# A depthwise 31x31 convolution with its block rows taken in pairs

## The edit

Output block rows are taken in pairs (0,1) and (2,3), of blocks T0 (same row), T1 and T-1 (neighbouring rows). In place of four products with T0, T1, T0, T-1 for the two rows of a pair and their two inputs, there are three: the summed filters T0+T-1 and T0+T1 ("both") on one row each, and T0 on the difference of the two rows ("diff"). The third result is added to one row and subtracted from the other. The neighbours outside the pair are still taken by themselves ("across").

The summed filter is made once for all channels and written to DRAM beside the padded one, and each channel loads, splits and keeps both. GpSimd makes the difference of the block rows; ScalarE and VectorE split it. ScalarE copies the inner product out of PSUM, and VectorE adds and subtracts it before the transpose back. Input buffers go from 4 to 3, filter buffers from 3 to 2, PSUM buffers from 3 of two banks to 2 of three, the low part of the filter and the transposed output from 2 to 1. The product with the low filter now comes first. Several offsets between the engines' steps move. The diff is cut to what matters:

```diff
+GLEN = (2 * BR - 1) * PITCH + 5 * BC
+GWLEN = WLEN - BR * PITCH
...
-    XR, TR = 4, 3
+    XR, TR = 3, 2
+    ROW, COL, INNER = 0, 1, 2
...
-        zt = sb("zt", [P, 2, NYB * BR // QR, HW])
+        xd = sb("xd", [P, 2, 2 * NXB, BATCH])
+        xd_hi = sb("xd_hi", [P, 2, 2 * NXB, BATCH], F32R)
+        xd_lo = sb("xd_lo", [P, 2, 2 * NXB, BATCH], F32R)
+        inner = sb("inner", [P, 2 * NXB, BATCH])
+        zc = sb("zc", [P, 2 * NXB, 2, BATCH])
+        zt = sb("zt", [P, NYB * BR // QR, HW])
         toep = sb("toep", [P, TR, TLEN])
         toep_hi = sb("toep_hi", [P, 2, NDX * NDY * P], F32R)
-        toep_lo = sb("toep_lo", [P, 2, NDX * NDY * P], F32R)
+        toep_lo = sb("toep_lo", [P, NDX * NDY * P], F32R)
+        gtoep = sb("gtoep", [P, TR, GLEN])
+        gtoep_hi = sb("gtoep_hi", [P, 2, NDX * 2 * P], F32R)
+        gtoep_lo = sb("gtoep_lo", [P, NDX * 2 * P], F32R)
...
-        ps_conv = ctx.enter_context(nc.psum_tensor("ps_conv", [P, 3, 2, 512], F32))
+        ps_conv = ctx.enter_context(nc.psum_tensor("ps_conv", [P, 2, 3, 512], F32))
...
-            for k in range(-8, NCH + 3):
+            for k in range(-6, NCH + 2):
...
+            def load_filter(c):
+                if c >= TR:
+                    sp.wait_ge(t_split, c - TR + 1)
+                for pad, dst, n in ((wpad, toep, TLEN), (gpad, gtoep, GLEN)):
+                    src = pad[c:c + 1, :]
+                    src = bass.AP(src.tensor, src.offset, [[PITCH, BR], [1, BC], [1, n]])
+                    sp.dma_start(dst[:, c % TR, :], src).then_inc(t_loaded[c % TR], 16)
+
+            sp.dma_start(wst, weight.rearrange("c a h w -> c (a h w)")).then_inc(w_loaded, 16)
+            load_x(0)
+            sp.wait_ge(w_padded, 2)
+            sp.dma_start(wpad, wpd).then_inc(wpad_stored, 16)
+            sp.dma_start(gpad, gpd).then_inc(wpad_stored, 16)
             sp.dma_start(cst[:, :], const).then_inc(const_loaded, 16)
             sp.dma_start(biasb[:, :], conv_bias.rearrange("(a c) -> a c", a=1).broadcast_to((P, C))).then_inc(
                 const_loaded, 16)
+            sp.wait_ge(wpad_stored, 32)
+            for c in range(TR):
+                load_filter(c)
...
+                c = channel(k, 2)
+                if c is not None and c >= TR:
+                    load_filter(c)
+                g = group(k, -6)
+                if g is not None and g >= 1:
+                    load_x(g)
+                g = group(k, 3)
...
+                c = channel(k, 1)
+                if c is not None:
+                    pool.wait_ge(turned, c + 1)
+                    if c >= 2:
+                        pool.wait_ge(x_split, c - 1)
+                    rows = by_pair(xt[:, c % 2, :, :, :])
+                    pool.tensor_tensor(xd[:, c % 2, :, :], rows[:, :, 0, :], rows[:, :, 1, :],
+                                       ALU.subtract).then_inc(diffed, 1)
...
+                c = channel(k, -1)
+                if c is not None:
+                    act.wait_ge(conv_ps, c + 1)
+                    if c >= 1:
+                        act.wait_ge(combined, c)
+                    act.activation(inner[:, :, :], ps_conv[:, c % 2, INNER, 0:2 * NXB * BATCH].rearrange(
+                        "p (m n) -> p m n", n=BATCH), ACT.Copy).then_inc(evicted, 1)
...
-                    act.wait_ge(t_loaded[c % TR], 16 * (c // TR + 1))
+                    act.wait_ge(t_loaded[c % TR], 32 * (c // TR + 1))
                     if c >= 2:
                         act.wait_ge(conv_ps, c - 1)
-                    act.activation(by_block(toep_hi, c), blocks_of(toep[:, c % TR, :]), ACT.Copy).then_inc(t_high, 1)
+                    act.activation(by_block(toep_hi[:, c % 2, :]), blocks_of(toep[:, c % TR, :], TLEN, NDY),
+                                   ACT.Copy).then_inc(t_high, 1)
+                    act.activation(by_block(gtoep_hi[:, c % 2, :]), blocks_of(gtoep[:, c % TR, :], GLEN, 2),
+                                   ACT.Copy).then_inc(t_high, 1)
                     act.wait_ge(turned, c + 1)
                     act.activation(xt_hi[:, c % 2, :, :, :], xt[:, c % 2, :, :, :], ACT.Copy).then_inc(x_high, 1)
-                g = group(k, -5)
+                    act.wait_ge(diffed, c + 1)
+                    act.activation(xd_hi[:, c % 2, :, :], xd[:, c % 2, :, :], ACT.Copy).then_inc(d_high, 1)
+                g = group(k, -3)
+                if g is not None:
+                    act.wait_ge(var_done, g + 1)
+                    act.activation(mom[:, g % 2, 3:4], mom[:, g % 2, 2:3], ACT.Ln, bias=eps[:, :]).then_inc(log_done, 1)
+                    act.wait_ge(log_done, g + 1)
+                    act.activation(aff[:, g % 2, 0:1], mom[:, g % 2, 3:4], ACT.Exp, scale=-0.5).then_inc(std_done, 1)
+                g = group(k, -4)
                 if g is not None:
                     act.wait_ge(x_loaded[g % XR], 192 * (g // XR + 1))
                     if g >= 2:
                         act.wait_ge(moments, g - 1)
                     stats(xin[:, g % XR], [sums[:, g % 2, q:q + 1] for q in range(2)], sums_done)
-                g = group(k, -4)
-                if g is not None:
-                    act.wait_ge(var_done, g + 1)
-                    act.activation(mom[:, g % 2, 3:4], mom[:, g % 2, 2:3], ACT.Ln, bias=eps[:, :]).then_inc(log_done, 1)
-                    act.wait_ge(log_done, g + 1)
-                    act.activation(aff[:, g % 2, 0:1], mom[:, g % 2, 3:4], ACT.Exp, scale=-0.5).then_inc(std_done, 1)
...
+            dve.tensor_tensor(gpd, wpd[:, 0:GWLEN], wpd[:, BR * PITCH:BR * PITCH + GWLEN], ALU.add).then_inc(w_padded, 1)
...
+                c = channel(k, -1)
+                if c is not None:
+                    g, ch = divmod(c, GC)
+                    dve.wait_ge(conv_ps, c + 1)
+                    dve.wait_ge(evicted, c + 1)
+                    for t, op in ((ROW, ALU.add), (COL, ALU.subtract)):
+                        ins = dve.tensor_tensor(zc[:, :, t, :], ps_conv[:, c % 2, t, 0:2 * NXB * BATCH].rearrange(
+                            "p (m n) -> p m n", n=BATCH), inner[:, :, :], op)
+                    ins.then_inc(combined, 1)
+                    dve.wait_ge(combined, c + 1)
+                    dve.transpose(natural_blocks(zt[:, :, :].rearrange("p r w -> p (r w)")),
+                                  zc[:, :, :, :].rearrange("p m t n -> p (m t n)")).then_inc(turned_back, 1)
+                    if ch == 0 and g >= 2:
+                        dve.wait_ge(x1_stored[g % 2], 192 * (g // 2))
+                        dve.wait_ge(sums1_done, g - 1)
+                    dve.wait_ge(turned_back, c + 1)
+                    for r, y in ((slice(0, P), slice(0, NYB - 1)), (slice(0, HALF), slice(NYB - 1, NYB))):
+                        ins = dve.scalar_tensor_tensor(
+                            x1t[r, g % 2, ch, y, :], zt[r, y.start * QR:y.stop * QR, :].rearrange(
+                                "p (y r) w -> p y (r w)", r=QR), biasb[r, c:c + 1], xin[r, g % XR, ch, y, :],
+                            ALU.add, ALU.add)
+                    ins.then_inc(x1_done, 1)
                 c = channel(k, 1)
                 if c is not None:
-                    dve.wait_ge(x_high, c + 1)
-                    dve.tensor_tensor(xt_lo[:, c % 2, :, :, :], xt[:, c % 2, :, :, :],
-                                      xt_hi[:, c % 2, :, :, :].bitcast(F32), ALU.subtract).then_inc(x_split, 1)
-                c = channel(k, -1)
-                if c is not None:
-                    dve.wait_ge(conv_ps, c + 1)
-                    dve.transpose(natural_blocks(zt[:, c % 2, :, :].rearrange("p r w -> p (r w)")),
-                                  ps_conv[:, c % 3, :, 0:NXB * 2 * BATCH].rearrange("p h (b n) -> p b h n",
-                                                                                   b=NXB)).then_inc(turned_back, 1)
-                c = channel(k, 1)
-                if c is not None:
-                    dve.wait_ge(t_high, c + 1)
-                    dve.tensor_tensor(by_block(toep_lo, c), blocks_of(toep[:, c % TR, :]),
-                                      by_block(toep_hi, c).bitcast(F32), ALU.subtract).then_inc(t_split, 1)
-                g = group(k, -4)
+                    dve.wait_ge(t_high, 2 * c + 2)
+                    if c >= 1:
+                        dve.wait_ge(conv_lo, c)
+                    dve.tensor_tensor(by_block(toep_lo[:, :]), blocks_of(toep[:, c % TR, :], TLEN, NDY),
+                                      by_block(toep_hi[:, c % 2, :]).bitcast(F32), ALU.subtract)
+                    dve.tensor_tensor(by_block(gtoep_lo[:, :]), blocks_of(gtoep[:, c % TR, :], GLEN, 2),
+                                      by_block(gtoep_hi[:, c % 2, :]).bitcast(F32), ALU.subtract).then_inc(t_split, 1)
+                g = group(k, -3)
                 if g is not None:
...
+                    dve.wait_ge(x_high, c + 1)
+                    dve.tensor_tensor(xt_lo[:, c % 2, :, :, :], xt[:, c % 2, :, :, :],
```

(129 more changed lines are left out.)

## The program it belongs to

```python
def _L0_conv_ref(x, weight, bias_term):       # weight [96, 1, 31, 31]
    out = jax.lax.conv_general_dilated(x, weight, window_strides=(1, 1), padding=[(15, 15), (15, 15)],
        dimension_numbers=('NCHW', 'OIHW', 'NCHW'), feature_group_count=96)
    return out + bias_term[None, :, None, None]
...
x = x + _L0_conv_ref(_gn(x), L0_conv_weight, L0_conv_bias_term)
x = x + _L1_conv_ref(_gn(x), ...)             # shifted 7x7 windows, 12 heads, MLP of 384
return x
```

## Where the time went without the edit

| what | value |
|---|---|
| time, median of three runs | 5526.23 us |
| profiled execution, its own time | 5534.25 us |
| profiled execution, span | 5532.4 us |
| granted TensorE clock, mean | 0.975 |
| busy over the span: PE, DVE, ACT, POOL | 92%, 64%, 63%, 59% |
| HBM traffic | 409.02 MB read, 316.46 MB written |

### One profiled run, no edit

The page is one execution under the profiler, slowest core; times in us unless marked ns, Lnnn a source line. Parts: engine busy times, 40 slices in busy tenths (PEclk is TensorE's granted clock), DMA queues, the critical chain, the costliest instruction groups (busy, mean ns, idle before and its releaser), DMA issues.

```text
span 5532.4 us, 226904 instructions
## 1 busy us (share of the span) xinstructions
PE 5091.4 (92%) x96016; PEld 3962.3 (72%) x96016; DVE 3516.9 (64%) x5851; ACT 3512.6 (63%) x5398; POOL 3278.0 (59%) x4463
## 2 busy tenths in 40 slices
PE   7999999997899999999999999999999999999998
PEld 7999999996566666666666666666666666666665
DVE  4444444443577777777777777777777777777774
ACT  4444444443577777677677777767777777777775
POOL 1000000001577777777777777777777777777774
PEclk9999999998699999999999999999999999999996
DMA  6555455452666666666666666666666666666662
GB/s 164 125 126 136 123 142 127 125 129 56 135 138 141 141 141 137 142 138 136 143 138 139 140 142 139 138 142 139 139 138 142 138 137 144 139 141 139 142 141 49
DMA packets 1154820, 740.27 MB, mean 134 GB/s; under 512 B 452852, under 2 KB 1141076, under 8 KB 1153716
## 3 DMA queue, kind: packets, MB, share of 16 engines
q1 hardware_dynamic: 1153812, 725.76, 59.1%
HBM read 409.02 MB, written 316.46 MB: 131 GB/s over the span
## 4 chain that ended last, share of the span: by engine, by line
PE 45%; ACT 16%; issue 9%; DVE 6%; ACTq 0%; POOL 0%; DVEq 0%; POOLq 0%
PE ps_ring L1138 9%; PE ps_pv L1071 6%; ACT L818 6%; PE ps_ring L1008 4%; PE ps_xc L1113 4%; PE ps_t L1025 4%; PE ps_ring L1130 4%; ACT b_lg L775 3%; PE ps_s L1025 3%; ACT b_mid L803 3%; PE ps_ring L1010 3%; DVE b_h L921 3%; DVE b_rest L932 3%; PE ps_ring L1009 3%; ACT b_rstd L780 2%
## 5 line engine op out<-in xcount | busy, mean ns | idle before, releaser
L889 DVE TENSOR_REDUCE b_mx<-ps_s 113x12 f32<-113x588 f32 x1024 | 780.3, 762 | 154.0 <-PE ps_s L1025 153.5
L788 ACT ACTIVATE b_probs_t<-ps_t 128x588 f32<-128x588 f32 x1024 | 666.5, 651 | 324.2 <-PE ps_t L1025 324.1
L694 POOL TENSOR_TENSOR b_mid_lo<-b_mid,b_mid_hi 128x392 fp32r<-128x392 f32 x768 | 793.3, 1033 | 43.3
L225 POOL TENSOR_SCALAR xn<-xin,aff 128x2016 f32<-128x2016 f32 x64 | 93.3, 1468 | 1153.0 <-DVE aff L332 1153.0
L1071 PEld LDWEIGHTS ps_pv<-b_vd,b_probs_t 128*49 128x49 f32 x24576 | 615.1, 127 | 162.0 <-issue 153.0
L1071 PE MATMUL ps_pv<-b_vd,b_probs_t 128*49 128x18 f32 x24576 | 665.7, 200 | 0.0
L749 POOL TENSOR_TENSOR b_outs<-b_y,b_xs 96x392 f32<-96x392 f32 x256 | 316.9, 1238 | 446.8 <-DVE b_y L970 446.8
L775 ACT ACTIVATE b_lg<-ps_ring,b_cols 96x392 f32<-96x392 f32 x512 | 298.4, 583 | 382.9 <-PE ps_ring L1017 379.8
L803 ACT ACTIVATE b_mid<-ps_ring,b_cols 128x392 f32<-128x392 f32 x768 | 423.5, 585 | 134.5 <-PE ps_ring L1010 131.5
L927 DVE TENSOR_TENSOR b_sq_lo<-b_sq,b_sq_hi 96x392 fp32r<-96x392 f32 x256 | 288.8, 1128 | 334.2 <-ACT b_sq_hi L796 334.2
L291 DVE TENSOR_TENSOR xt_lo<-xt,xt_hi 128x896 fp32r<-128x896 f32 x96 | 104.9, 1093 | 601.7 <-ACT xt_hi L254 601.7
(11 more groups left out here) (134 smaller groups left out, 12205.7 us busy)
## 6 DMA issues: line engine op xcount, KB each, us to landing
stacked_qk<-b_planes SPq DMA_DIRECT2D x512, 220.5 KB, 2.9
b_q_st<-stacked_qk SPq DMA_DIRECT2D x512, 220.5 KB, 4.3
b_k_st<-stacked_qk SPq DMA_DIRECT2D x512, 220.5 KB, 5.6
toep<-filters_padded SPq DMA_DIRECT2D x96, 936.5 KB, 7.0
stacked_qk<-b_planes SPq DMA_DIRECT2D x512, 147.0 KB, 2.3
stacked_qk<-b_planes SPq DMA_DIRECT2D x512, 73.5 KB, 1.8
b_xs<-x_scratch SPq DMA_DIRECT2D x224, 147.0 KB, 2.8
out<-b_outs SPq DMA_DIRECT2D x224, 147.0 KB, 3.2
```

What stands on the lines that cost most here:

```text
L694: pool.tensor_tensor(mid_lo[:, m, :], mid[:, m, :], mid_hi[:, m, :].bitcast(F32), ALU.subtract).then_inc(S["mid_split"], 1)
L788: act.activation(pt[:, p, :].rearrange("k (e n) -> k e n", e=2), ps_t[:, :, 0:HPAIR * TOK], ACT.Exp, scale=float(DH) ** -0.5).then_inc(S[" ...
L889: dve.tensor_reduce(mx[0:rows_q, :].rearrange("q (e m p) -> q e m p", e=2, p=PAIRS)[:, :, :, p], ps_s[0:rows_q, :, 0:HPAIR * TOK].rearrang ...
```

## Forecast, written ahead of the run

TensorE was taken to bound the convolution at 11.2 us a channel, a ScalarE-VectorE loop raising this to 11.5 from 13.6: 201 us saved, some 5 given back, so 5330 us, range 5295 to 5410.

## Timing with the edit

Change in run time: -2.4%.

The changed kernel takes 5385.5 us (median of four runs, 5381.61 to 5403.44) against 5525.06 us for the kernel before (four runs). The ratio is 0.9755, 95% interval 0.9731 to 0.978: about 140 us faster.

A forecast was written before the change was run, and what follows sets the result against it.

The forecast's parts named there:

- TensorE bounds the convolution, and the new product takes 3.72 us: Convolution: TensorE busy all 900 us, 13.6 us a channel; each product 3.72 us in place of 4.50, three taking 11.2 us.
- The split behind it: Within a convolution product: ten long matmuls take 1.56 us, ten short 1.38; the new product is 2.34 + 1.38 us.
- VectorE at about 10 us a channel, ScalarE 2.4 us more: Convolution: added combinations, low summed filter and differences bring VectorE to about 10 us a channel; ScalarE gains about 2.4 us.
- A ring of moments, statistics and eviction of 34.3 us would cost a little more than TensorE's 33.8: ScalarE and VectorE loop: moments, statistics, eviction, two and three quarter VectorE steps, about 34.3 us for three channels.
- The larger filter load would hurt only if transfers kept to 134 GB/s, and this was doubted: Filter load grows from 936.5 KB to 1.56 MB; at 134 GB/s a channel needs 17.5 us, the kernel about 5900.
- Some 5 us given back at the start: At the convolution's start, some 5 us of the 201 us saved were expected to be lost.

## Review

### Why the prediction was right, and which step of it missed

The main cause of the outcome: TensorE's work per channel fell from three products of 4.50 us to three of 3.69, and a ring through the sync queue, 36.1 us for three channels, let through only part of that gain. The ring runs like this: VectorE's residual of one channel in three releases the next twelve input loads, the queue issues these and twelve stores, then the filter loads; they land, ScalarE works through the filter, the statistics and the inner product, and VectorE comes to the next such residual. TensorE needs 33.4 us for three channels. The kernel gained 140 us; with the stores moved one step later in the queue, and nothing else, it took 5311.82 us and gained some 220.

The time fell inside the stated range because the ring was only 0.9 us a channel above TensorE. Nothing in the prediction bounded it, so that is partly luck.

**TensorE bounds the convolution, and the new product takes 3.72 us.** Right: 3.69 measured, 11.1 us a channel. The split behind it was wrong, and its errors cancelled. I took the first ten matmuls of an old product as 1.56 us. That window ended while the tenth was in flight, as its count (x11, one of them the matmul ahead) could have told. In the kernel before, the groups by shape show the first of the next twenty, with 448 columns, in flight from 711.94 and not at 711.92. Cut there, the windows view gives:

```profile
710.23:711.94 1.71, 1.71 (x12) 1.68 (x12) 0.00 (x0) 1.45 (x1) 0.00 (x0) 1.00 0.22 49
711.94:714.73 2.79, 2.79 (x22) 2.76 (x21) 1.50 (x2) 1.25 (x2) 0.00 (x0) 1.00 0.00 0
```

Ten long matmuls take 1.71 us and ten short ones 2.79 - 1.71 = 1.08 us, not 1.38. A short one costs somewhat under two thirds of a long one, not "nearly as much". The right split gives 2.57 + 1.08 = 3.65 us. In the changed kernel the starts within one dx are:

```profile
703.88 0.31 PE L446 MATMUL ps_conv<-xt_hi,gtoep_lo 128*128 128x320 f32 x1
704.03 0.31 PE L448 MATMUL ps_conv<-xt_hi,gtoep_lo 128*128 128x320 f32 x1
704.17 0.24 PE L450 MATMUL ps_conv<-xt_hi,toep_lo 128*128 128x160 f32 x1
704.25 0.27 PE L452 MATMUL ps_conv<-xt_hi,toep_lo 128*128 128x160 f32 x1
704.36 0.35 PE L454 MATMUL ps_conv<-xd_hi,toep_lo 128*128 128x320 f32 x1
704.55 0.37 PE L446 MATMUL ps_conv<-xt_hi,gtoep_hi 128*128 128x448 f32 x1
```

From start to start: 0.15 and 0.14 us for the long ones, 0.08 and 0.11 for the short ones, 0.19 for the long one behind them. Half the columns do not halve the time. The Trainium skill says (TensorE: Matmul & The Clock Gate, Back-to-back issue gap) that in a stream of weight loads and matmuls the spacing is set by both; the trace is in keeping with it, as each of these matmuls, long or short, has a weight load of 0.19 us in its record, but no run here tells the two apart.

**VectorE at about 10 us a channel, ScalarE 2.4 us more.** Right for VectorE, a little high for ScalarE. From 300 to 1100 us, at 12.05 us a channel, VectorE is busy 649 us, 9.8 a channel; ScalarE 553 us, 8.3 against 6.2 before, 2.1 more.

**A ring of moments, statistics and eviction of 34.3 us would cost a little more than TensorE's 33.8.** This step missed. The waits it spoke of are there (ScalarE stands 3.5 us before the logarithm in every third channel), but the ring had slack. With the stores moved one step later the whole turn was 33.41 us with this ring in place, so it is no longer than that and not 34.3. With the logarithm put behind the statistics that wait vanished and the time stayed, 5393.1 us. It was charged 24 us; it costs nothing.

**The larger filter load would hurt only if transfers kept to 134 GB/s, and this was doubted.** The doubt was right on bandwidth: from 300 to 1100 us the changed kernel moves 201 GB/s, and 212 once the stores are moved. But bandwidth was the wrong question. The filter buffers are fewer, the load lands 9.7 us after its issue instead of 7, and it is issued behind 24 others at about half a microsecond each, 12.5 us. Those two plus ScalarE's and VectorE's work up to the residual that releases the next input loads make 36.1 us. By the code the input loads wait for that residual because there are three input buffers in place of four; with four they would wait for an older one, and by my estimate the ring would fall to 36.1 - 6.7 = 29.4 us, below TensorE. That was not run. I looked at the engines' order of waits and at the size of the transfers, never at the order in which the sync queue issues them. Beyond what TensorE alone asks, the prediction allowed 0.3 us a channel; the ring took 0.9. The 0.6 us between them, 96 times, is about the 55 us from 5330 to 5385.5.

**Some 5 us given back at the start.** Right: 4.9 us.

How the cause was told apart: leaving out 20 of the 25 matmuls of one product changed the time by 12 us (25 by the ratios to the kernel before) where TensorE's own would have been 280. Moving the stores brought 74 us. Loading only one of the two filter copies, with the queue's order left alone, brought 73. Each of the last two takes away a different link of the same ring.

The Trainium skill states (DMA: Bandwidth & Descriptors, Issuing engines are not separate DMA queues) that issuing DMAs from several engines saves only the sequencer's issue time, "which is usually small relative to the DMA itself". For one transfer the trace agrees: an input load or a store is issued in about 0.5 us and lands in 1.9 to 2.7. But here 24 issues in a row, 12.5 us, stood ahead of one load that lands in 9.7 us, and they lay on the path.

### What to carry to other kernels

When a change puts work on a queue that issues transfers, write down that queue's order as one would an engine's: issue time of what stands ahead, landing, the engine that reads, and what releases the next turn. If the loop closes, compare it with the bounding engine's time for the same turn. A transfer share under 1 says nothing about such a ring. And cut a window at the start of an instruction that the trace shows, not where a model of the columns would put it.

### What the runs showed that was not expected

A short stall of TensorE can cost more than its length. In the changed kernel TensorE waits 2.1 us until 748.75, resumes, and from about 749.4 runs some three microseconds at half the clock, 1.2 GHz in place of 2.4. Windows view:

```profile
712.60:716.30 3.70, 3.67 (x25) 3.64 (x26) 3.67 (x6) 0.06 (x1) 1.15 (x1) 1.00 1.07 238
...
746.00:748.00 2.00, 0.64 (x5) 0.41 (x4) 2.00 (x2) 0.54 (x1) 0.00 (x0) 1.00 1.09 243
...
749.40:752.60 3.20, 3.20 (x15) 3.15 (x14) 3.17 (x6) 0.00 (x0) 1.14 (x1) 0.52 1.04 240
```

A stall of 0.55 us, until 712.63, was followed by the full clock (first line). Since TensorE was not in the ring, the dips cost this kernel nothing: with most of the low product left out the granted clock fell to 0.88 over 800 us, and the kernel was no slower. In a kernel that TensorE bounds they would cost time.

Twelve stores of 84 and 112 KB, put behind a filter load in the queue, landed in a median of 6.6 and 7.1 us instead of 1.9 and 2.1, and the kernel was 74 us faster for it. A transfer's latency matters only where something waits.
